# Expert units written out with constant counts, the first product in three fp32r terms, scatters that wait two units back, and a new order of two steps of attention

**Trace summary.** One profiled execution on the slowest core, in us unless ns is written; L12 is line 12 of the kernel. 1 busy time (PEld: TensorE's weight loads), 2 busy tenths in 40 slices (PEclk: granted clock), 3 DMA queues, 4 the chain that ended last, 5 costly groups with the idle time before them and its releaser, 6 DMA issues.

```text
span 1861.0 us, 75937 instructions
## 1 busy us (share of the span) xinstructions
PE 1741.2 (94%) x27232; PEld 1521.0 (82%) x27233; DVE 1165.5 (63%) x4030; ACT 934.1 (50%) x3389; POOL 1166.1 (63%) x1166
## 2 busy tenths in 40 slices
PE   6999999999999999999999965999999999999996
PEld 5878877787777778788787755999999999999995
DVE  4677777777777777777777555444544545554442
ACT  3555555555555555555555433444444444444442
POOL 2577777677777767676777645555555555555554
PEclk9999999999999999999999867999999999999998
DMA  5643344434344333444343326777777777777774
GB/s 127 165 124 104 108 112 114 117 97 113 103 115 112 111 109 104 116 112 118 94 116 96 96 65 219 159 158 162 160 160 161 160 161 160 161 159 162 158 161 65
DMA packets 205337, 240.86 MB, mean 129 GB/s; under 512 B 25594, under 2 KB 170250, under 8 KB 204794
## 3 DMA queue, kind: packets, MB, share of 16 engines
q1 hardware_dynamic: 163786, 182.01, 34.3%
q0 software_dynamic: 41280, 55.11, 18.4%
HBM read 155.19 MB, written 84.34 MB: 129 GB/s over the span
## 4 chain that ended last, share of the span: by engine, by line
PE 77%; DVE 13%; ACT 3%; issue 3%; DMA 1%; POOL 1%; SPq 1%; DVEq 0%; ACTq 0%; POOLq 0%
PE pf_h L766 20%; PE pf_y L793 15%; PE ps_s L634 8%; PE ps_o L662 6%; PE ps_vy L699 5%; PE ps_vy L739 5%; PE ps_qk L586 5%; PE ps_t L645 4%; PE ps_qk L593 3%; DVE w L965 3%; PE ps_vy L723 3%; PE pf_x L779 2%; ACT s_sb L1125 2%; DVE st L842 2%; DVE x_sb L877 2%
## 5 line engine op out<-in xcount | busy, mean ns | idle before, releaser
L1323 POOL DMA_INDIRECT out<-f_y,f_id x212 | 343.9, 1622 | 339.5 <-DMA out<-f_y,f_id 241.6
L1125 ACT ACTIVATE s_sb<-ps_s,mx 128x120 f32<-128x120 f32 x784 | 277.3, 363 | 304.2 <-DVE mx L995 304.1
L766 PE MATMUL pf_h<-f_xT,f_w 128*128 128x256 f32 x1696 | 385.9, 381 | 3.2 <-DMA f_w<-in_W 2.0
L1248 POOL TENSOR_TENSOR s_sb<-s_sb,rs 128x360 f32<-128x360 f32 x336 | 220.6, 657 | 260.6 <-DVE rs L1007 256.6
L766 PEld LDWEIGHTS pf_h<-f_xT,f_w 128*128 128x128 f32 x1696 | 315.4, 191 | 43.2 <-DMA f_w<-in_W 2.4
L1083 DVE CAST f_hh<-f_h 128x512 fp32r<-128x512 f32 x212 | 105.9, 499 | 304.1 <-ACT f_h L1212 303.7
L1212 ACT ACTIVATE f_h<-pf_h,b_sb 128x256 f32<-128x256 f32 x424 | 178.2, 471 | 184.1 <-PE pf_h L766 102.8
L1290 POOL DMA_INDIRECT slots<-xn,pos x224 | 220.9, 986 | 58.1 <-issue 53.3
L634 PE MATMUL ps_s<-k_pad,q_bd 128*64 128x70 f32 (+2 forms) x5152 | 246.9, 236 | 1.0 <-issue 1.0
L793 PE MATMUL pf_y<-w_hi,f_hh 128*128 x848 | 244.1, 288 | 0.0
L995 DVE TENSOR_REDUCE mx<-ps_s 128x3 f32<-128x360 f32 x336 | 149.8, 446 | 148.4 <-PE ps_s L634 148.3
(11 more groups left out here) (134 smaller groups left out, 3683.2 us busy)
## 6 DMA issues: line engine op xcount, KB each, us to landing
f_w<-in_W SPq DMA_DIRECT2D x106, 512.0 KB, 4.1
f_x<-slots SPq DMA_DIRECT2D x106, 272.0 KB, 2.8
v_win<-v_pad SPq DMA_DIRECT2D x488, 40.0 KB
v_win<-v_pad SPq DMA_DIRECT2D x244, 60.0 KB
x_in<-in_x SPq DMA_DIRECT2D x56, 224.0 KB, 3.5
v_pad<-v_sb SPq DMA_DIRECT2D x224, 56.0 KB
x_res<-in_x SPq DMA_DIRECT2D x56, 224.0 KB, 2.8
out<-x_sb SPq DMA_DIRECT2D x56, 224.0 KB, 3.2
```

Of the source, the lines that this page charges most:

```text
L766: mm = pe.matmul(pf_h[2 * n.parity + half][:, k, :], f_w1[:, n.slot(4), c, P * hc:P * hc + P], f_xT[:, n.parity, c, :], start=(c == 0), st ...
L1125: mm = act.activation(s_sb[:, kb, t, :], ps_s[kb % 2][:, t], ACT.Exp, bias=mx[:, kb, t:t + 1], accum_out=sm[:, kb, t:t + 1])
L1248: pool.tensor_tensor(s_sb[:, kb, 0:n, :], s_sb[:, kb, 0:n, :], rs[:, kb, 0:n].unsqueeze(2).broadcast_to([P, n, KK]), ALU.mult).then_inc(pr ...
L1323: pool.indirect_dma_start(out, bass.IndirectOffsetOnAxis(ap=f_id[:, i.slot(4), h, :], axis=0), f_y[:, i.parity, h, :], None, compute_op=AL ...
```

**Starting point.**

| what | before |
|---|---|
| median of 3 runs | 1857.91 us (1854.19 to 1861.78) |
| the profiled execution, its time / its span | 1862.87 us / 1861.0 us |
| TensorE busy, share of the span | 1741.2 us, 94% |
| VectorE, ScalarE, GpSimd busy | 1165.5, 934.1, 1166.1 us |
| in the chain that ended last: pf_h (L766), pf_y (L793), pf_x (L779) | 20%, 15%, 2% |
| DMA busy, mean share of 16 engines, in the expert stage | 0.76 |

**Reference program.**

```python
def _L0_conv_ref(x, wq, bq, wk, bk, wv, bv, wo, bo):
    q, k, v = (to_nh(x @ w.T + b_) for w, b_ in ((wq, bq), (wk, bk), (wv, bv)))
    k_unf, v_unf = _unfold(k), _unfold(v)            # 7 x 7 window
    logits = jnp.einsum('ndhw,ndkhw->nkhw', q, k_unf) * scale
    attn = jax.nn.softmax(logits, axis=1)
    out = jnp.einsum('nkhw,ndkhw->ndhw', attn, v_unf)
...
    return out @ wo.T + bo

def _L0_ffn_ref(x, gate_w, gate_b, W1, b1, W2, b2):
    probs = jax.nn.softmax(xf @ gate_w + gate_b, axis=-1)
    top2_vals, top2_idx = jax.lax.top_k(probs, 2)
    cw = jnp.zeros((N, Ee)).at[jnp.arange(N)[:, None], top2_idx].add(top2_vals)
    def step(acc, params):
        w1, bb1, w2, bb2, we = params
        h = jax.nn.gelu(xf @ w1 + bb1, approximate=False)
        return (acc + we[:, None] * (h @ w2 + bb2), None)
...
x = x + _L0_conv_ref(_ln_c(x), ...)
t = t + _L0_ffn_ref(_ln_t(t), ...)
```

**Modification.** The loop of units becomes straight code in which every semaphore is waited for with a constant. W1 comes in one contiguous row for each partition; ScalarE copies it to fp32r (`f_wh`), VectorE keeps the rest (`f_wl`), and the transposed input is split in the same way (`f_xh`, `f_xl`); the first product is three fp32r terms. The transposition runs one unit earlier. A scatter waits for the scatters two units back, and for those of the unit before only where an expert begins, by a count kept in the table. In attention ScalarE copies `pT` ahead of the exponentials, and GpSimd adds the residual's bias ahead of the multiplication by the inverse sum.

```diff
         def run(e, body, total=NBANDS, lead=4, after=3, unroll=2):
-            if total == NBANDS:
+            if total in (NBANDS, NU):
                 for c in range(-lead, total + after):
                     body(Band(0, c, total, unroll))
                 return
...
+            link(dve.scalar_tensor_tensor(out=table[:, 2, :], in0=t_st[:], scalar=16.0, in1=lnd_sb[:], op0=ALU.mult, op1=ALU.add))
...
 # TensorE, unit i
-                    for count in due(first_weights_loaded[n.slot(4)], n.turn(16, 16, ring=4)):
-                        pe.wait_ge(first_weights_loaded[n.slot(4)], count)
-                    for count in due(slots_turned_kept, n.lin(1, 1)):
-                        pe.wait_ge(slots_turned_kept, count)
+                    for count in due(first_weights_low, n.lin(1, 1)):
+                        pe.wait_ge(first_weights_low, count)
+                    for count in due(slots_turned_low, n.lin(1, 1)):
+                        pe.wait_ge(slots_turned_low, count)
...
-                            for c in range(G):
-                                mm = pe.matmul(pf_h[2 * n.parity + half][:, k, :], f_w1[:, n.slot(4), c, P * hc:P * hc + P], f_xT[:, n.parity, c, :],
-                                               start=(c == 0), stop=(c == G - 1))
+                            parts = [(w_, x_, c) for c in range(G) for w_, x_ in ((f_wh, f_xh), (f_wl, f_xh), (f_wh, f_xl))]
+                            for at, (w_, x_, c) in enumerate(parts):
+                                mm = pe.matmul(pf_h[2 * n.parity + half][:, k, :], w_[:, n.parity, c, P * hc:P * hc + P], x_[:, n.parity, c, :],
+                                               start=(at == 0), stop=(at == len(parts) - 1))
...
-                n = i.at(2)
+                n = i.at(3)
                 if n.inside:
...
                             mm = pe.transpose(pf_x[n.parity][:, c, P * h:P * h + P], f_x[:, n.slot(4), h, P * c:P * c + P], id_sb[:, :])
...
 # VectorE, unit i: first in its turn, and after f_cw
+                n = i.at(2)
+                if n.inside:
+                    for count in due(first_weights_high, n.lin(1, 1)):
+                        dve.wait_ge(first_weights_high, count)
...
+                    dve.tensor_tensor(f_wl[:, n.parity], f_w1[:, n.slot(4)], f_wh[:, n.parity].bitcast(F32), ALU.subtract).then_inc(first_weights_low, 1)
...
+                n = i.at(3)
+                if n.inside:
...
+                    dve.tensor_tensor(f_xl[:, n.parity], pf_x[n.parity][:], f_xh[:, n.parity].bitcast(F32), ALU.subtract).then_inc(slots_turned_low, 1)
                 if i.inside:
                     bias = bass.AP(b2_sb[:].tensor, expert_of(i) * C, [[E * C, P], [1, C]])
...
 # ScalarE, attention: the copy of pT stands ahead of the exponentials
+                    b, kb = lag(j, k, 4)
+                    if b.inside:
...
+                        act.copy(pT[0:KK, kb % 2, 0:n, :], ps_t[kb % 2][0:KK, 0:n, :]).then_inc(turned_probabilities_kept, 1)
                     b, kb = lag(j, k, 1)
                     if b.inside:
...
 # ScalarE, unit i: first in its turn
+                n = i.at(2)
+                if n.inside:
...
+                    act.copy(f_wh[:, n.parity], f_w1[:, n.slot(4)]).then_inc(first_weights_high, 1)
...
-                    act.copy(f_xT[:, n.parity], pf_x[n.parity][:]).then_inc(slots_turned_kept, 1)
+                    act.copy(f_xh[:, n.parity], pf_x[n.parity][:]).then_inc(slots_turned_high, 1)
...
-                        act.activation(f_y[:, i.parity, h, :], f_t[:, h, :], ACT.Copy, scale=f_cw[:, i.slot(4), h, :]).then_inc(expert_out_weighted, 1)
+                        act.activation(f_y[:, i.slot(4), h, :], f_t[:, h, :], ACT.Copy, scale=f_cw[:, i.slot(4), h, :]).then_inc(expert_out_weighted, 1)
...
 # GpSimd, unit i
+                    landed = nc.values_load(table[0:1, 2, bass.ds(i.lin(1), 1)], engines=[mybir.EngineType.Pool],
+                                            min_val=16, max_val=16 * (NU // 2 + 1))
...
                             for was in range(2):
-                                for count in due(expert_out_added[was], i.lin(16), pool):
-                                    pool.wait_ge(expert_out_added[was], count)
+                                for count in due(expert_out_added[i.parity][was], i.turn(16, 16), pool):
+                                    pool.wait_ge(expert_out_added[i.parity][was], count)
+                                pool.wait_ge(expert_out_added[1 - i.parity][was], pool.lower_val(landed))
+                                pool.wait_ge(zeros_made, 1)
```

More of the change, by code:

```diff
@@ L129, in build @@
         x_tok = x.rearrange("n h w c -> (n h w) c")
-        HID = W1.shape[2]
+        HID = W1.shape[2] // G
         HC = HID // P
-        table = sb("table", [1, 2, NU], mybir.dt.int32)
+        table = sb("table", [1, 3, NU], mybir.dt.int32)
         base_sb = sb("base_sb", [P, 1, E])
@@ L137, in build @@
         tno_sb = sb("tno_sb", [1, NU])
+        lnd_sb = sb("lnd_sb", [1, NU])
         slot_base = sb("slot_base", [P, 2, E])
@@ L145, in build @@
         xn2 = sb("xn2", [P, 2, 2, ROW])
+        clear_sb = sb("clear_sb", [P, C])
         pos = sb("pos", [P, 2, 4], mybir.dt.int32)
@@ L244, in build @@
         f_cw = keep_sb("f_cw", [P, 4, 2, 1])
-        f_xT = keep_sb("f_xT", [P, 2, G, PAIR])
+        f_xh = keep_sb("f_xh", [P, 2, G, PAIR], F32R)
+        f_xl = keep_sb("f_xl", [P, 2, G, PAIR], F32R)
         f_w1 = keep_sb("f_w1", [P, 4, G, HID])
+        f_wh = keep_sb("f_wh", [P, 2, G, HID], F32R)
+        f_wl = keep_sb("f_wl", [P, 2, G, HID], F32R)
         f_h = keep_sb("f_h", [P, 2, HC, PAIR])
@@ L250, in build @@
         f_t = keep_sb("f_t", [P, 2, C])
-        f_y = keep_sb("f_y", [P, 2, 2, C])
+        f_y = keep_sb("f_y", [P, 4, 2, C])
         ON_POOL = (1, 3, 5, 7)
@@ L336, in build @@
         first_weights_loaded = [sem(f"first_weights_loaded{p}") for p in range(4)]
-        slots_turned_kept = sem("slots_turned_kept", NU)
+        first_weights_high = sem("first_weights_high", NU)
+        first_weights_low = sem("first_weights_low", NU)
+        slots_turned_high = sem("slots_turned_high", NU)
+        slots_turned_low = sem("slots_turned_low", NU)
         hidden_made = sem("hidden_made", 2 * NU)
@@ L344, in build @@
         expert_out_weighted = sem("expert_out_weighted", 2 * NU)
-        expert_out_added = [sem(f"expert_out_added{h}", 16 * NU) for h in range(2)]
+        expert_out_added = [[sem(f"expert_out_added{p}{h}", 16 * (NU // 2 + 1)) for h in range(2)] for p in range(2)]
         def due(s, value, alone=None):
@@ L374, in run @@
                 body(Band(0, c, total, unroll))
-        TAB_STEPS = 15
+        TAB_STEPS = 18
         PAIRS = {"total": NU, "lead": 4, "after": 1, "unroll": 4}
@@ L543, in _ @@
                 sp.wait_ge(tokens_dispatched[p], totals[id(tokens_dispatched[p])])
-            sp.wait_ge(dummy_rows_stored, 16 * (2 + E))
+            sp.wait_ge(dummy_rows_stored, 16 * (1 + E))
             sp.wait_ge(table_steps, TAB_STEPS)
@@ L557, in ffn @@
                                            max_val=E * NS, skip_runtime_bounds_check_because="the table is clamped to it")
-                    sp.dma_start(f_x[:, n.slot(4)], bass.AP(slots.tensor, first * ROW, [[ROW, P], [P * ROW, 2], [1, ROW]])
+                    sp.dma_start(f_x[:, n.slot(4)], bass.AP(slots.tensor, first * ROW, [[2 * ROW, P], [ROW, 2], [1, ROW]])
                                  ).then_inc(slots_loaded[n.slot(4)], 16)
@@ L562, in ffn @@
                 if n.inside:
-                    for count in due(hidden_made, n.lin(2, -6), sp):
-                        sp.wait_ge(hidden_made, count)
+                    for count in due(first_weights_low, n.lin(1, -3), sp):
+                        sp.wait_ge(first_weights_low, count)
                     e = nc.values_load(table[0:1, 0, bass.ds(n.lin(1), 1)], engines=[mybir.EngineType.SP], min_val=0,
                                        max_val=E - 1, skip_runtime_bounds_check_because="the table is clamped to it")
-                    sp.dma_start(f_w1[:, n.slot(4)], bass.AP(W1.tensor, e * (G * P * HID), [[HID, P], [P * HID, G], [1, HID]])
+                    sp.dma_start(f_w1[:, n.slot(4)], bass.AP(W1.tensor, e * (P * G * HID), [[G * HID, P], [HID, G], [1, HID]])
                                  ).then_inc(first_weights_loaded[n.slot(4)], 16)
             run(sp, ffn, **PAIRS)
-            for h in range(2):
-                sp.wait_ge(expert_out_added[h], 16 * NU)
+            for p in range(2):
+                for h in range(2):
+                    sp.wait_ge(expert_out_added[p][h], 16 * (NU // 2 + 1))
         @block.tensor
@@ L614, in body @@
                         if j.c == 0 and k == 0:
-                            for count in due(weights_loaded, 16 * 11):
+                            for count in due(weights_loaded, 16 * 12):
                                 pe.wait_ge(weights_loaded, count)
@@ L774, in ffn @@
```

(70 more changed lines are left out.)

11 lines of the change are left out of this document (6 added, 5 removed).

**Forecast.** Attention and 106 expert units set the time, the units newly bound by a ScalarE and VectorE loop. 1858 + 40 (units) - 28 (attention) + 4 (between stages) = 1874, leaned to 1872 us; range 1815 to 1908 us.

**Outcome.** New time over old: 0.9645, so faster.

The changed kernel takes 1794.24 us (median of 4 runs, 1792.55 to 1795.6); the kernel before took 1859.85 us in the runs beside it (1854.19 to 1866.83). The ratio is 0.9645, 95% interval 0.961 to 0.9681: 66 us faster. 1872 us had been forecast.

What follows compares the result with a forecast made beforehand.

Steps and rivals of the forecast that it cites:

- The loop of ScalarE and VectorE: Expert units: f_y, f_wh, f_wl to the bias sums close a loop that sets 7.0 us a unit, against 6.62 before.
- the estimate added to the operations: Expert units: 0.35 us for f_cw and hand-overs between engines, put on top of 6.65 us of operations.
- the units were put at 40 us more: Expert stage: a unit goes from 6.62 to 7.0 us, so 106 units cost 40 us more.
- TensorE needs 0.9 us less for the first product: Expert units: 24 fp32r matmuls take about 0.9 us off TensorE, to some 5.75 us a unit.
- The scatter's wait was hidden: Expert units: the scatter's wait goes away, but it was hidden behind TensorE; no saving was counted.
- Attention gains 28 us: Attention: with pT copied ahead of the exponentials, most of TensorE's wait for pT goes; 28 us saved over about 1050 us.
- GpSimd's order is worth nothing: Attention: the new order on GpSimd was counted as nothing.
- Four microseconds more between the stages: Between the stages: three more table steps, the cleared rows and the first split add about 4 us.
- TensorE is never idle before: Expert stage before the change: TensorE busy 640 us of 640, 6.62 us a unit.
- what it saves becomes idle time: Expert stage: the saving on TensorE becomes idle time, as the ScalarE and VectorE loop sets 7.0 us a unit.

**Why the prediction was wrong.**

It forecast 1872 us, slower by 14 us, in a range of 1815 to 1908. The kernel took 1794.24 us against 1859.85, 66 us less. The cause is in two stages: 42 us come from the expert units, whose turn fell from 6.67 to 6.27 us because the first product in three fp32r terms takes TensorE less time and the scatters no longer wait for the unit before; 34 us come from attention, most of them because GpSimd's addition of the residual's bias (the bias add) was moved to a time at which it no longer holds up VectorE: put back, it costs 24 us. About 8 us are lost again between and behind the stages.

1. *The loop of ScalarE and VectorE sets the pace of a unit, at 7.0 us.* The loop is ScalarE's weighting of the output (f_y) and its copy of W1 (f_wh), then VectorE's work from the rest of W1 (f_wl) to the bias sums that the next f_y waits for. It is there and does set the pace; its size was wrong, and with it the sign of the whole forecast. One turn measures 6.26 us. Two runs show that this loop binds: with f_wh put ahead of f_y, which opens it, the turn fell to 6.10 us and the kernel to 1773.66 us; with a spare copy that put f_wh 0.30 us later, the turn rose by 0.30 us and the kernel to 1821.27 us. The step that failed is the estimate added to the operations: the prediction summed their durations to 6.65 us and put 0.35 us on top for f_cw and the hand-overs. In the trace a hand-over that waits costs 0.03 to 0.04 us, while an operation behind another on the same engine that does not wait starts 0.08 to 0.10 us before the other's record ends; and the two casts took 0.42 us, not 0.49. The path holds both f_y and only the first bias sum, where the prediction counted one f_y and two sums; that changes the sum by less than 0.1 us. With f_cw's 0.16 us it nets to 0.4 us less than the plain sum instead of 0.35 more. Over 106 units the 0.73 us between 7.0 and 6.27 make 77 us, nearly all of the 78 us between the forecast and the result: the units were put at 40 us more and measured 42 less, and no other term missed by more than about 6 us.

2. *TensorE needs 0.9 us less for the first product, 5.75 us a unit.* The direction was right, the size not. The prediction took it from the chain's rounded shares of the whole span, which make 3.5 and 2.6 us a unit. The chain of waits itself gives 3.45 us for the 16 fp32 matmul instructions of a unit in the kernel before (its line stands below: start us, us, what), and 2.86 us for the 24 fp32r matmuls of a unit in the run that opened the loop, where nothing holds them up: 0.6 us less. In that run a turn was 6.10 us, so the loop at 6.27 us costs only some 0.17 us a unit over what TensorE needs. With the first product back in fp32 alone the turn was 6.64 us and the kernel 1826.1 us.

```profile
1502.23 3.45 PE pf_h L766 x16
```

3. *The scatter's wait was hidden, so freeing it is worth nothing.* It was hidden in the kernel before: GpSimd waited 239 of 640 us for landed scatters there, but TensorE's 6.6 us a unit set the pace. In the shorter unit it is not: with the scatters waiting one unit back again, the turn was 6.78 us and the kernel took 1849.3 us, 55 us more than with them free. The shorter product and the free scatters each bring almost nothing alone, because the other limit lay at nearly the same length. A saving on the first limit is worth only the distance to the second, so every one of them has to be priced at the new pace.

4. *Attention gains 28 us, because the copy of pT no longer stands behind the exponentials; GpSimd's order is worth nothing.* The sum was close (34 us) by luck, as the cause was the wrong one of the two. With ScalarE's order put back the kernel took 1794.95 us, no change; with GpSimd's put back it took 1818.32 us, though from 200 to 700 us TensorE did not wait for `pT` in either. The wait for `pT` that the trace of before showed was the end of a longer chain: GpSimd's bias add (1.27 us) ran while VectorE had to multiply four columns of two SBUF tiles (`w`). That took 1.20 us instead of 0.14 us and held up the maxima behind it, then the exponentials, then the copy of pT, for which TensorE's next product waited 0.58 us. A run that kept GpSimd's old order and only moved `w`, with the gate operations behind it, past the maxima took 1785.77 us, so it is the collision that costs, not the order itself. The page before had it in sight: `DVE w L965` with 3% of the chain, for an operation on 112 x 4 elements; in the trace 51 of them take 1198 ns on average, out of all proportion. The kernel before (timeline: bias add, `w`, the exponentials behind the maxima):

```profile
616.06 1.27 POOL L1262 TENSOR_TENSOR x_res<-x_res,bo_sb 112x512 f32<-112x512 f32 x1
...
616.16 1.20 DVE L965 TENSOR_TENSOR w<-dif,dinv 112x4 f32<-112x4 f32 x1
...
618.07 0.36 ACT L1125 ACTIVATE s_sb<-ps_s,mx 128x120 f32<-128x120 f32 x1 [2.57 <-DVE mx L995]
```

   The Trainium skill, "SBUF — State Buffer", section "SBUF: two separate sides", says that VectorE and GpSimd share a pair of SBUF ports as an exclusive lock: an operation of VectorE with two SBUF inputs and one of GpSimd that reads SBUF exclude each other for a whole instruction. These traces agree: 1.20 against 0.14 us for `w`, ending within 0.03 us of the bias add, while the maxima, whose input lies in PSUM, run through it.

5. *Four microseconds more between the stages.* 4.6 us were measured. The sum is near by luck: it had nothing for what looks like a second collision, read from the traces only. The table's subtraction on 1 x 106 elements took 4.52 us before and 11.32 us after, 6.8 us more, and ends 0.13 us after GpSimd's four subtractions of W2.

6. *TensorE is never idle before, and what it saves becomes idle time.* The first half was right. The second failed: of the 0.6 us saved in a unit, 0.4 us came out of the turn, and the profile shows no idle time for the rest. TensorE read 640 of 640 us before, where it was the limit, and 600 of 600 after, where the loop was and opening it brought 21 us. The Trainium skill, "Perfetto Trace Analysis", section "Identifying the Most-Contended Engine", says that matmul busy time is no good measure of how close a kernel is to roofline, as matmuls are pipelined; this case agrees, as both stages read 100% with different limits. The loop showed instead in VectorE's wait of 1.59 us for ScalarE in every unit.

What stays open: straight code against the loop of four was not run alone; the run with the first product in fp32, which has straight code, bounds it at 0.03 us a unit while TensorE sets the pace. Why the kernel with GpSimd's old order and `w` moved beats the changed kernel by 8 us is open too: in the traces its last slot numbers stand at 1075.0 us, within the 1073.8 to 1082.4 us of the kernels that share the changed kernel's attention. So is the cause of the 3.6 us more behind the last first product.

**What to carry to other kernels.**

Price a loop between two in-order engines start to start from a timeline, not by adding mean durations and a margin: here the margin's sign decided the forecast. When one limit is taken away, list every other loop with its own length in the old trace (scatter to landed scatter, VectorE with ScalarE), because a wait that was hidden at the old pace sets the new one. And look for short operations with long durations in the chain: here four columns that took more than a microsecond were held up by another engine, and moving either of the two was the cure.

**What the hardware showed that was not expected.**

A small VectorE operation did not get in between GpSimd operations that stand in a row. In the changed kernel the 1 x 106 subtraction starts while GpSimd issues the DMAs of the cleared rows, and lasts until all four of GpSimd's 128 x 1024 subtractions are over (VectorE's line first, then GpSimd's):

```profile
1085.66 11.32 DVE L1063 TENSOR_TENSOR t_st<-tno_sb,t_st 1x106 f32<-1x106 f32 x1
...
1085.38 2.20 POOL L1336 DMA_DIRECT2D out<-clear_sb  x4
1087.60 4.66 POOL L1339 TENSOR_TENSOR w_lo<-w_first,w_hi 128x1024 fp32r<-128x1024 f32 x2
1092.22 4.63 POOL L1339 TENSOR_TENSOR w_lo<-w_next,w_hi 128x1024 fp32r<-128x1024 f32 x2
```

GpSimd ends at 1096.85 us, VectorE at 1096.98. In all seven variants of the changed kernel it took 11.29 to 11.33 us. In the kernel before, where only two of GpSimd's subtractions stood in a row (1119.30 to 1123.95 us), it took 4.52 us and ended 0.14 us after them. VectorE's operations of the same size around it take 0.20 to 0.26 us, so it could have been done before GpSimd's first subtraction, which starts 1.9 us behind it in the changed kernel; why it was not is not shown. The reverse stands in the kernel before: one of GpSimd's subtractions took 6.83 us instead of 2.3 while four of VectorE's ran in a row (1124.91 to 1129.52 us). No run separated the two engines here.

The same sign is still in the changed kernel's attention. `xn`, 112 x 256 elements from `x_sb`, takes 1.77 us where GpSimd multiplies `q_bd` (607.69 to 609.46 us, against 607.64 to 609.31) and 0.40 us right behind it. Whether moving one of them gains time was not tried.
